# A transformer layer on eight cores: three row buffers and interleaved loads at the begin, norms one step ahead at the seam to the feed-forward

## What was changed

The begin gets a third buffer for token rows. Row 2 is requested after weight chunk 2, chunks 4 to 7 are requested in the loop between rows, and a row's norm (`scales`, `normalise`) is put ahead of the eviction of the row before. At the seam slots 0 to 3 have their tails every 6 units instead of every 7, slot 4's tail stands at the end of the output stage, and the tails and turns of slots 4 to 7 stand at other blocks c of the feed-forward; the `slot_out` calls move with them.

```diff
--- before.py
+++ after.py
@@ -92,7 +92,7 @@
 
 OUNITS = [(hb, p, 4 * hb + k) for hb in range(2) for p in range(8) for k in range(4)]
 NOU = len(OUNITS)
-TAIL_AT = {32 + 1 + 7 * k: k for k in range(4)}
+TAIL_AT = {32 + 1 + 6 * k: k for k in range(4)}
 TURN_AT = {u + 5: k for u, k in TAIL_AT.items()}
 STORE_AT = {u + 2: k for u, k in TURN_AT.items()}
 
@@ -219,10 +219,10 @@
 
     def qkv_stage():
         s_gp, s_inv, s_pos, s_flag, s_scl = sems("pre", "gp inv pos flag scl")
-        s_x0, s_x1, s_var, s_sd, s_st, s_nm, s_tp, s_xh, s_xlo = sems("ln", "x0 x1 var sd st nm tp xh xlo")
+        s_x0, s_x1, s_x2, s_var, s_sd, s_st, s_nm, s_tp, s_xh, s_xlo = sems("ln", "x0 x1 x2 var sd st nm tp xh xlo")
         s_ang, s_sin, s_tab = sems("rope", "ang sin tab")
         s_vf, s_rp, s_hi, s_lo, ch = sems("pj", "vf rp hi lo ch")
-        s_x = (s_x0, s_x1)
+        s_x = (s_x0, s_x1, s_x2)
         xth, xtl = place(0, NE * T, BF16), place(64, NE * T, BF16)
         cost, sint, xr = place(168, T), place(176, T), place(184, 4096)
         vo = [place(200 + b, PW) for b in range(2)]
@@ -238,7 +238,7 @@
             return x[:, 4 * b * T:4 * (b + 1) * T].rearrange('p (j c) -> p j c', c=T)[:, :, ts(i)]
 
         def xrow(i):
-            return xr[:, ts(i % 2, E)]
+            return place((184, 192, 176)[i % 3], E)
 
         def t1(u):
             return xr[:, 2048 + 512 * (u % 2):2560 + 512 * (u % 2)]
@@ -256,9 +256,9 @@
 
         def on_sync(sync):
             def load(i):
-                if i >= 2:
-                    sync.wait_ge(s_tp.h, i - 1)
-                sync.dma_start(out=xrow(i), in_=xkv[ts(i), :]).then_inc(s_x[i % 2].h, 16)
+                if i >= 3:
+                    sync.wait_ge(s_tp.h, i - 2)
+                sync.dma_start(out=xrow(i), in_=xkv[ts(i), :]).then_inc(s_x[i % 3].h, 16)
 
             def store(u):
                 p, a, b = UNITS[u]
@@ -280,12 +280,16 @@
             sync.dma_start(out=posf[:, 0:1], in_=bass.AP(pos.tensor, 0, [[0, 128], [1, 1]])).then_inc(s_flag.h, 16)
             sync.dma_start(out=posf[:, 1:2], in_=bass.AP(pos.tensor, TQ, [[0, 128], [1, 1]])).then_inc(s_flag.h, 16)
             sync.dma_start(out=cost, in_=bass.AP(pos.tensor, 0, [[0, 128], [1, T]])).then_inc(s_pos.h, 16)
-            for q in range(2, 8):
-                chunk(sync, q)
+            chunk(sync, 2)
+            load(2)
+            chunk(sync, 3)
             u = 0
             for i in range(NT):
-                if i + 2 < NT:
-                    load(i + 2)
+                if i + 3 < NT:
+                    load(i + 3)
+                if i < 2:
+                    chunk(sync, 4 + 2 * i)
+                    chunk(sync, 5 + 2 * i)
                 if i == 2:
                     sync.dma_start(out=sgate_p[:], in_=sgin.rearrange('one (c p) -> (one p) c', p=128), allow_slow_non_contiguous=True).then_inc(s_scl.h, 16)
                     sync.dma_start(out=sup_p[:], in_=suin.rearrange('one (c p) -> (one p) c', p=128), allow_slow_non_contiguous=True).then_inc(s_scl.h, 16)
@@ -352,11 +356,10 @@
             for i in range(NT):
                 if i + 1 < NT:
                     deviation(i + 1)
+                    normalise(i + 1)
                 for b in range(4):
                     sc.wait_ge(s_tp.h, i + 1)
                     sc.activation(xt_tile(xth, b, i), PB[b][:].rearrange('p (j c) -> p j c', c=128), ACTF.Copy).then_inc(s_xh.h, 1)
-                if i + 1 < NT:
-                    normalise(i + 1)
                 while i and u < AFTER_LN[i - 1]:
                     evict(u)
                     u += 1
@@ -372,7 +375,7 @@
 
         def on_vector(v):
             def stats(i):
-                v.wait_ge(s_x[i % 2].h, 16 * (i // 2 + 1))
+                v.wait_ge(s_x[i % 3].h, 16 * (i // 3 + 1))
                 a = 32 * (i % 2)
                 for k in range(4):
                     bs = v.bn_stats(st[:, a + 6 * k:a + 6 * k + 6], xrow(i)[:, ts(k, 512)])
@@ -446,11 +449,10 @@
             for i in range(NT):
                 if i + 1 < NT:
                     stats(i + 1)
+                    scales(i + 1)
                 for b in range(4):
                     v.wait_ge(s_xh.h, 4 * i + b + 1)
                     v.tensor_sub(xt_tile(xtl, b, i), PB[b][:].rearrange('p (j c) -> p j c', c=128), xt_tile(xth, b, i)).then_inc(s_xlo.h, 1)
-                if i + 1 < NT:
-                    scales(i + 1)
             v.wait_ge(s_inv.h, 1)
             v.wait_ge(s_pos.h, 16)
             v.wait_ge(s_tp.h, NT)
@@ -877,6 +879,7 @@
                     tail_scalar(sc, TAIL_AT[u])
                 if u in TURN_AT:
                     turned_scalar(sc, TURN_AT[u])
+            tail_scalar(sc, 4)
 
         def on_vector(v):
             for u in range(NOU):
@@ -888,6 +891,8 @@
                     tail_vector(v, TAIL_AT[u])
                 if u in TURN_AT:
                     turned_vector(v, TURN_AT[u])
+            v.wait_ge(s_bs.h, NOU)
+            tail_vector(v, 4)
 
         return on_sync, on_gpsimd, on_scalar, on_vector, on_tensor
 
@@ -920,8 +925,8 @@
             return fusl_b[:, ts(o - 8, 512)] if o < 32 else fusl_c[:, ts(o - 32, 512)]
 
 
-        TAIL_C = {0: 4, 1: 5, 3: 6, 5: 7}
-        TURN_C = {1: 4, 3: 5, 5: 6, 7: 7}
+        TAIL_C = {0: 5, 2: 6, 3: 7}
+        TURN_C = {1: 4, 2: 5, 4: 6, 5: 7}
 
         def xh(j):
             return xt2[:, j * 512:(j + 1) * 512]
@@ -980,8 +985,8 @@
                     rows_in(0)
                 if w == 6:
                     sync.dma_start(out=sdb, in_=bass.AP(sdin.tensor, 0, [[0, 128], [1, E]])).then_inc(s_sdb.h, 16)
-                if w in (9, 13, 17, 21):
-                    slot_out(sync, 4 + (w - 9) // 4)
+                if w - 7 in (2, 4, 8, 10):
+                    slot_out(sync, TURN_C[(w - 7) // 2])
                 if w == 136:
                     rows_in(1)
                 for hg in range(4):
```

## The program it belongs to

```python
def _layernorm(x, axis=-1, eps=1e-5):
    m = jnp.mean(x, axis=axis, keepdims=True)
    v = jnp.var(x, axis=axis, keepdims=True)
    return (x - m) / jnp.sqrt(v + eps)

# x (4, 2048, 2048) f32; H = 16 heads of D = 128; FFN 2048 -> 8192 -> 2048, int8 weights
def attn(x, wq, wk, wv, wo):           # q, k, v = x @ w.T, split in heads
    q = q * cos + _rotate_half(q) * sin
    k = k * cos + _rotate_half(k) * sin
    scores = jnp.einsum('bhqd,bhkd->bhqk', q, k) / sqrt(D)     # causal
    prob = jax.nn.softmax(where(mask, scores, -inf), axis=-1)
    out = jnp.einsum('bhqk,bhkd->bhqd', prob, v)
    return out.reshape(B, T, E) @ wo.T
def ffn(x, ...):
    gate = silu((x @ w_gate) * s_gate)
    up = (x @ w_up) * s_up
    return ((gate * up) @ w_down) * s_down

x = x + _layernorm(attn(_layernorm(x)))
x = x + _layernorm(ffn(_layernorm(x)))
```

## The kernel as it stood

| | before |
|---|---|
| times of 3 runs | 5577.82, 5935.4, 6282.47 us |
| the profiled execution's own time | 5579.39 us |
| its span, slowest core | 5577.9 us (cores: 5567.6 to 5577.9) |
| PE busy | 5357.4 us, 96% |
| DVE, ACT, POOL busy | 22%, 12%, 30% |
| granted TensorE clock, per core | 0.985 to 0.987 |
| L864 to L866, output stage | 1024 matmuls a line of 128x256 |
| L1031/L1032, gate and up of the feed-forward | 4096 matmuls a line of 128x512 |

### Its profile

The page is one execution under the profiler, slowest core; times in us unless marked ns, Lnnn a source line. Parts: engine busy times, 40 slices in busy tenths (PEclk is TensorE's granted clock), DMA queues, the critical chain, the costliest instruction groups (busy, mean ns, idle before and its releaser), DMA issues.

```text
span 5577.9 us, 74156 instructions; the slowest of 8 cores (5567.6 to 5577.9 us)
## 1 busy us (share of the span) xinstructions
PE 5357.4 (96%) x29404; PEld 2965.6 (53%) x29792; DVE 1203.7 (22%) x1784; ACT 662.7 (12%) x1156; POOL 1660.5 (30%) x1229
## 2 busy tenths in 40 slices
PE   5999999999999999999979999999999999999998
PEld 5988864444444555558844444444444444444443
DVE  3310013333344555530312111110001111110001
ACT  3210000000001222220212000000000000000000
POOL 1111111111232666545522222222222222222221
PEclk8999999999999999999989999999999999999999
DMA  4211111111222121113532111112111221111112
GB/s 122 89 52 53 48 50 52 44 57 51 65 92 74 69 85 68 58 42 99 158 113 85 38 40 38 38 38 68 55 46 44 91 76 40 38 38 38 38 39 83
DMA packets 222451, 350.92 MB, mean 63 GB/s; under 512 B 66208, under 2 KB 131744, under 8 KB 214688
## 3 DMA queue, kind: packets, MB, share of 16 engines
q1 hardware_dynamic: 222112, 346.16, 20.1%
HBM read 274.79 MB, written 71.30 MB: 62 GB/s over the span
## 4 chain that ended last, share of the span: by engine, by line
PE 91%; DVE 4%; DMA 1%; issue 1%; ACT 1%; SPq 1%; POOL 1%; DVEq 0%; ACTq 0%; POOLq 0%
PE pb L1032 16%; PE pb L1031 15%; PE pb L1051 8%; PE pb L1050 8%; PE pb L502 6%; PE pb L500 6%; PE pb L501 6%; PE pb L492 4%; PE pb L493 4%; PE pb L494 4%; PE pb L644 4%; DVE arena L708 2%; PE pb L864 2%; PE pb L865 2%; PE pb L866 2%
## 5 line engine op out<-in xcount | busy, mean ns | idle before, releaser
L1032 PE MATMUL pb<-arena 128*128 128x512 bf16 x4096 | 1556.5, 380 | 18.6 <-DMA arena<-x2lt_lo 9.8
L1031 PE MATMUL pb<-arena 128*128 128x512 bf16 x3931 | 1494.1, 380 | 3.6 <-DVE arena L1098 3.6
L1011 POOL CAST arena<-arena 128x2048 bf16<-128x2048 int8 x384 | 728.0, 1896 | 2000.9 <-PE pb L1032 1341.2
L1051 PE MATMUL pb<-arena 128*128 128x512 bf16 x2048 | 776.2, 379 | 4.3
L1050 PE MATMUL pb<-arena 128*128 128x512 bf16 x1966 | 745.1, 379 | 0.0
L1031 PEld LDWEIGHTS pb<-arena 128*128 128x128 bf16 x4096 | 402.0, 98 | 499.3 <-issue 19.0
L1032 PEld LDWEIGHTS pb<-arena 128*128 128x128 bf16 x4096 | 401.7, 98 | 485.3 <-issue 4.5
L182 POOL CAST arena<-arena 128x1024 bf16<-128x1024 f32 x160 | 173.1, 1082 | 1534.9 <-DMA arena<-w_qkv 1391.7
L492 PE MATMUL pb<-arena 128*128 128x256 bf16 x2048 | 563.6, 275 | 39.8 <-DVE arena L451 39.8
L501 PE MATMUL pb<-arena 128*128 128x512 bf16 x1505 | 570.4, 379 | 1.6
L502 PE MATMUL pb<-arena 128*128 128x512 bf16 x1505 | 570.4, 379 | 1.6
(11 more groups left out here) (134 smaller groups left out, 4973.4 us busy)
## 6 DMA issues: line engine op xcount, KB each, us to landing
arena<-w_qkv SPq DMA_DIRECT2D x96, 512.0 KB, 4.0
arena<-w_o SPq DMA_DIRECT2D x64, 512.0 KB, 3.8
arena<-w_gate SPq DMA_DIRECT2D x128, 256.0 KB, 2.6
arena<-w_up SPq DMA_DIRECT2D x128, 256.0 KB, 2.6
arena<-w_down SPq DMA_DIRECT2D x128, 256.0 KB, 2.6
arena<-x_kv SPq DMA_DIRECT2D x24, 1024.0 KB, 6.9
v_sp<-arena SPq DMA_DIRECT2D x128, 128.0 KB, 1.8
arena<-v_sp SPq DMA_DIRECT2D x16, 1024.0 KB, 5.9
```

What stands on the lines that cost most here:

```text
L1011: g.tensor_copy(wt[w % NB], wi[w % N8]).then_inc(s_w.h, 1)
L1031: t.matmul(ps[:], wj, xh(j), start=j == 0, stop=False)
L1032: mm = t.matmul(ps[:], wj, xl(j), start=False, stop=j == NE - 1)
L1051: mm = t.matmul(ps[:], fusl(o)[:, ts(tt)], wj, start=False, stop=o == 63)
```

## Timing with the edit

Faster: a run takes 0.55% less time than it did.

| | before | after |
|---|---|---|
| ratio, with 95% interval | | 0.9945 (0.993 to 0.9961) |
| comparable times | 5576.0 to 5581.5 us | 5538.6, 5547.2, 5551.1, 5553.8 us |
| span of the profiled execution, slowest core | 5577.9 us | 5552.1 us |
| spans of the eight cores | 5567.6 to 5577.9 us | 5522.5 to 5552.1 us |
| granted clock, per core | 0.985 to 0.987 | 0.985 to 0.991 |

Within 2%: 0.9945 x 5578.3 gives 5547.6 us, 31 us less. The terms of the forecast summed to 40 us less, and it said 5540 us, 38 less. In some executions of every kernel here a group of cores is granted a lower clock for long; those that are several per cent longer for it are left out of all comparisons of times, and where a profile is of such an execution, the rows shown are of its other cores.

A forecast was written before the change was run, and what follows sets the result against it. The prediction took TensorE (96% busy) as the bound, with time won only where it waits: 5577.8 - 17 (begin) - 26 (seam) + 3 (w_o chunk) = 5538 us, stated as 5540, range 5518 to 5565 us.

The forecast's parts named there:

- Begin, forecast 17 us: Start of the kernel: TensorE's 39.8 us of waits for low halves of turned token rows fall to about 23 us.
- Read of x2lt_lo, forecast 9.8 us less 3 for w_o chunks: Feed-forward start: slot 3 turned earlier removes the 9.8 us wait; a slot written mid-piece delays the last w_o chunk, 3 us back.
- Slot 4's norm, forecast 13 us: Seam: slot 4's norm runs in the time of slot 3's earlier turn; its 16.3 us wait shrinks to about 3.
- The other turns, forecast 4 to 6 us each instead of 6.2: Late turns at the seam after slot 4's: queued behind the previous turn's eviction or a norm of some 16 us.
- the seam's forecast of 26 - 3 = 23 us: Seam: late-turn waits fall from 34.9 to about 18 us; with the 9.8 us that gives 26, less 3 for w_o.
- The way to a slower kernel that it feared: Norms ahead of evictions stall both engines when rows are late; feed-forward blocks 1 to 5 wait 5 to 10 us each: 5600 us.

## Afterwards

### Why the forecast was near, and why 7 us less than forecast arrived

**The outcome and its main cause.** The time fell because three waits of TensorE were removed: the one for the late token rows in the begin (19 us by the start of the output stage, 2469.9 to 2450.6 us), the one for the norm of slot 4 at the seam (19 to 20 us in the gate/up blocks; 21 us, 5556.5 instead of 5577.9 us, when slot 4's tail alone was moved), and the one for the late read of x2lt_lo, the low halves of the feed-forward's input (9.8 us, of which 7 reached the next stage). Each part alone gave nearly its share: the begin alone took 5557.2 us, the seam alone 5555.0, before 5576 to 5581. One execution of the changed kernel shows some 40 us in all (5538.6 us). The measured ratio of 0.9945 is 31 us, where the forecast of 5540 us was 38.

**The step that failed: the sum had no term for the clock after the seam.** The forecast added up waits and took the granted clock as given. In the changed kernel's profile the cores 2, 3, 6 and 7 were granted 0.81 for about 160 us between 2860 and 3054 us, did 192 matmuls in 50 us where the others did 234, and ended 20 us later; the slowest core is what is timed. 0.81 is neither of the clock's two levels (1.2 and 2.4 GHz as shares of full speed are 0.5 and 1.0). The Trainium skill, "TensorE: Matmul & The Clock Gate", section "Seeing it yourself", tells of a peak-current limiter that grants 13/16 = 81.2% to a whole die while three or more of its cores run dense matmuls. The trace agrees with the value. It doesn't agree with the rest: pairs of cores had it and not their dies, and all eight cores ran dense matmuls at 1.00 for most of 5500 us.

What starts such a stretch stays open. Neither half of the change brought one alone: in the profiles of the begin alone and of the seam alone no core had one, and with both halves it was absent from the kernel whose late turns stood at their old blocks. Other kernels too had cores 20 us or more longer: single times of the kernel before (5603.9 us), of the begin alone (5582.5 and 5617.9 us) and of the kernel with only row 2 requested early (5586.1 us). These have lower mean clocks on record but no trace. Of the comparable executions it was 1 of 17 for the kernel before, 2 of 7 for the begin alone, 1 of 3 with row 2 early, none of the 5 of the four other kernels, and 3 of 4 for the changed one. So it may be likelier with the change, but the changed kernel was not run again beside the others, and that was not settled.

**Begin, forecast 17 us: measured 19, but by only part of what was changed.** The reason was read rightly: row 2 was requested at 35.8 us behind six weight chunks. With that request alone moved to chunk 2, the sixth turn of rows came at 92.2 us instead of 102.1 (medians of the cores), and the time fell by 11 us; the scale loads then held up a later row, and only the third buffer took that out of the path (84.3 us). What the forecast passed over is the place of the norms. They stand ahead of the evictions, and the first value unit started at 27.9 us instead of 25.6 for it; with the norms put back behind, these waits fell from 23.4 to 19.1 us on one core (medians 22.2 and 20.3). The kernel then took 5534.2 us in one execution, but its cores end where the changed kernel's undisturbed cores do, so no gain in time is shown.

**Read of x2lt_lo, forecast 9.8 us less 3 for w_o chunks: near.** The stage before the feed-forward got 7.0 us shorter (365.8 to 358.8). The waits for the weight splits of the output stage, 6.7 to 8.2 us before, are 3.6 to 12.3 us after, by core; seven cores also wait 3.3 to 4.1 us for ScalarE's evictions, where before it was at most 0.6.

**Slot 4's norm, forecast 13 us: mis-sized.** A wait of 16.3 us was to shrink to 3. It went altogether, and with it came back the clock that the idle time had cost: with slot 4's tail alone moved, the clock between 2850 and 2900 us was 0.93 instead of 0.83, slot 4's turn took 1.9 us instead of 3.65, and the blocks got 20 us shorter.

**The other turns, forecast 4 to 6 us each instead of 6.2: wrong in sign.** They wait 20.8 us together (14.6 + 6.2, core 0) where they waited 18.6, since a turn one block behind another waits for that one's eviction, up to 9.4 us. With their old places and all else changed, the blocks lasted 915.4 us instead of 918.2. So the seam's forecast of 26 - 3 = 23 us met 7 + 19 = 26 by luck in part, because two errors nearly cancelled: slot 4's norm gave 7 us more, the other turns gave nothing. The whole met its range in the same way: undisturbed cores gained some 44 us (5522.5 to 5532.2 us after, 5567.6 to 5577.9 before) where 40 were added up, and the stretch at 0.81 took back more than that surplus. The way to a slower kernel that it feared, 5600 us with 5 to 10 us of wait in each of the blocks 1 to 5, didn't come: besides the turns, the gate/up matmuls of core 6 wait once, for 4.2 us.

### What to carry to other kernels

Where one queue issues everything, ask of each late transfer what was issued ahead of it: moving one request gave 11 us and one more buffer the rest of 19, while turning round the order of the work on the evicting engines cost 2 or 3 in the begin. Move a long dependent chain (here 16 us of norms between two engines) into a stretch where TensorE has other work; its price is the wait plus the clock after it (16.3 us of wait, 20 us of time). And read the spans of all cores: when some pairs of cores are 20 us longer than the rest, the time of the slowest says little about the edit.

### What the runs showed of the hardware that was not expected

After a wait of 16.3 us TensorE ran on at half the clock: its next 16 transposes took 3.65 us instead of 1.9 and the six matmuls behind them started 0.4 us apart instead of 0.2, some 3 us; the stage lost about 4 beyond the wait. And there is a granted clock of 0.81 that comes over pairs of cores amid dense matmuls and goes again while they go on: 192 matmuls in 50 us instead of 234, for about 160 us, 19 to 26 us in all. It can last far longer: in the traced execution of the kernel with slot 4's tail alone moved, cores 0 and 1 had it from 2000 us to their end and cores 2 and 3 from the begin to some 4400 us, so there too it came and went by pairs and not by dies.
